# Two-product float32 attention on eight cores: the last pair of heads gets its sums by squares, later transfers and an earlier shift

## The chip, the cores and the metric

The kernel runs on the 8 cores of one Trainium2 chip, every core with its own rows of the result and no exchange between cores. The metric is the device time of the slowest core in microseconds (us). Before the change it is 394.01 us, the median of three runs (393.75 to 394.02).

## The reference

```python
q = (x @ Wq).reshape(h, n, d)      # h = 8 heads, n = 2048 rows, d = 256
k = (x @ Wk).reshape(h, n, d)
v = (x @ Wv).reshape(h, n, d)
a = jnp.einsum('hnd,hmd->hnm', q, k) * scale
a = a + spatial_encoding + edge_encoding        # both are adj
mask = spatial_encoding == 0.0
a = jnp.where(mask, -1000000.0, a)
a = jax.nn.softmax(a, axis=-1)
a = jnp.where(mask, 0.0, a)
out = jnp.einsum('hnm,hmd->hnd', a, v)
out = out.transpose(1, 0, 2).reshape(n, h * d)
x = _layernorm(x + out @ Wout, axis=-1)
```

The reshape of a (2048, 2048) product to (8, 2048, 256) cuts it by rows: head h works with rows 256h to 256h+255 of x, which is why one head's keys are 8 blocks of 256 columns of Wk. Core c holds rows c, c+8, and so on of the result, 256 queries of every head.

## The kernel before, in words

Every float32 matmul is made of three float32r products of a high and a low part (`product`, lines 728 to 732): low times high, high times low, high times high. The high part is written by ScalarE (a rounding copy), the low part is the difference, by VectorE or GpSimd. Where this text says a half is split, these two instructions are meant: line 650 on ScalarE and line 558 on GpSimd or line 1003 on VectorE for an operand loaded from DRAM, line 668 and lines 592 or 1097 for probabilities, lines 655 and 1009 for products that come back from PSUM, lines 706 and 1139 for the accumulated output.

The work is cut into 4 pairs of heads (p) times 4 groups (u), 16 steps s = 4p + u. In a step TensorE makes `g` (queries times Wk, four banks), `s` (scores, four banks), and for the step four earlier, t = s - 4, `t` (the transfer: x rows times probabilities, `xr` and `pt`, two banks for each head: `("t", t, h, dc)`) and `o` (the weighing with Wv, four blocks of six matmuls `("o", t, dc, m)` that accumulate in `ot_acc`). The five PSUM banks of `ring` are handed round in the order of BANK_NO. TensorE waits on `bank_free`, which counts the banks that VectorE has emptied, and the others on `bank_full`.

The order of the work is one hand-written list, ITEMS, made by `schedule` (lines 130 to 213). Each engine walks the same list and picks out what is its own, so a move in the list moves an item on every engine that has a part in it. SyncE walks LOADS and puts its small exchanges (`exchanges`, line 471) between the loads by their place in ITEMS.

Around the end of a pair, in the last step of pair 3 (s = 15, t = 11), the order before is: four `g`, two transfers of head 0, the split of `("xr", 6)`, the scores, the fold of the running maximum (line 1041), the two transfers of head 1, the fold of the exponentials' sums on GpSimd (line 585), the item `sums` of pair 2 (four transposes of `running_sum` by TensorE, line 944, into a ring bank and a VectorE reduction, line 1102), the split of `("xr", 7)`, the item `top` (four transposes of `running_max`, line 944, then on VectorE the reduction of line 1053, the four-element maximum with `floor` of line 1056 and the copy of line 1057 that spreads it over `running_max`), `denom` (lines 1125 to 1133), two weighing blocks, `shift` (four transposes of the spread maximum into `shift_row`), and then the subtractions `cut` (line 1092), exponentials (line 660) and splits of step 12, among the last two weighing blocks and `ot`. `start` (line 872) does the first halves of three of the four outputs of pair 2, `out` the second halves (line 869). Then come the four transfers of step 12.

Pairs 0 and 1 (BLOCK_SUMS = 2) get their sums by squares instead: VectorE transposes `running_sum` in 32x32 squares (`turn`, line 1108), reduces them twice (`partial`, line 1115), SyncE stores `part_sum` and loads it back in quads (lines 475 to 485), and `denom` adds the quads (line 1123).

The copy of the maximum is ahead of the `shift` item: TensorE waits for `top_ready` before it transposes.

Of the kernel before, what the change touches and what calls it, by code (L numbers as in the profile page):

```python
# [20 lines left out]
KC = HIDDEN // P  # L21
TILES = ROWS // P
BANK = 512
PAIR = 2
PAIRS = HEADS // PAIR
GROUPS = BLOCKS // 2
STEPS = PAIRS * GROUPS
# [11 lines left out]
RING = 5  # L39
DMA_SCRATCH = 4096  # L40
WQ_HOME_FROM = 5
BLOCK_SUMS = 2
BLOCK_TOPS = (1, 2)
SQUARE = 32
SQUARES = PAIR * ROWS // SQUARE
# [16 lines left out]
BOTH = (0, 1)  # L62
# [7 lines left out]
def scores_of(s):  # L70

    items = []
    for kt in range(KC):
        items += [("s", s, kt, h) for h in range(PAIR)]
        if s % GROUPS or kt:
            items.append(("peak", s, kt, BOTH))
    return items


def cuts(s, *chunks):  # L80

    return [x for c in chunks for x in (("cut", s, c), ("exp", s, c))]


def halves(s, *chunks):

    return [x for c in chunks for x in (("hi", s, c), ("lo", s, c))]


def transfers(s, h):  # L90

    return [("t", s, h, dc) for dc in range(KC)]
# [7 lines left out]
def weighings(s):  # L100

    return [("o", s, dc, m) for dc in range(KC) for m in range(KC)]


def splits(*loads):

    return [("split", LOAD_NO[load]) for load in loads]
# [22 lines left out]
def schedule():  # L130

    items = prologue()
    for s in range(GROUPS, STEPS):
        p, u = divmod(s, GROUPS)
        t = s - GROUPS
        g, o = groups_of(s), weighings(t)
        if s > GROUPS and u == 0:
            items += [("q", p, 0), ("q", p, 1), ("denom", p - 2), ("spread", p - 1, BOTH)]
            items += splits(("wout", 2 * p - 3)) + [("cut", t, 0), ("out", p - 2, 0, 0), g[0], ("exp", t, 0)]
            items += [("cut", t, 1), ("out", p - 2, 0, 1), g[1]] + halves(t, 0) + [("cut", t, 2), ("exp", t, 1)]  # L140
            items += halves(t, 1) + [("cut", t, 3), g[2], ("exp", t, 2)] + halves(t, 2) + [("exp", t, 3), g[3]]
            items += halves(t, 3)
            items += [("out", p - 2, 1, i) for i in range(TILES)]
        elif s > GROUPS:
            items += g
        items += sums_of(t) + ([("arg", p - 1)] if u == 0 and p > 1 else [])

        tail = [("sumfold", p - 1), ("sums", p - 1)] if u == GROUPS - 1 else []
        by_blocks = u == GROUPS - 1 and p - 1 < BLOCK_SUMS
        if u == 0:  # L150
            moved = transfers(t, 0) + transfers(t, 1)
            items += [moved[0], ("cut", t + 1, 0)] + ([("byrow", p - 1)] if p - 1 in BLOCK_TOPS else [])
            items += [x for c in range(1, 4) for x in (moved[c], ("cut", t + 1, c))]
        else:
            items += transfers(t, 0)
        if s < STEPS - 1:
            late = transfers(t, 1) if u else []
            if by_blocks:
                items += [("sumfold", p - 1), ("turn", p - 1), late[0], ("partial", p - 1), late[1]]
            else:  # L160
                items += late + tail
            items += splits(("xr", 2 * p), ("xr", 2 * p + 1)) if tail else []
            if u == 0 and p > 1:
                items += splits(("wout", 2 * p - 2)) + (splits(("wout", 2 * p - 1)) if p == PAIRS - 1 else [])
            if u < GROUPS - 1:
                items += [("exp", t + 1, c) for c in range(4)]
            items += scores_of(s)
        else:
            items += splits(("xr", 2 * p)) + scores_of(s) + [("fold", p, BOTH)]
            items += transfers(t, 1) + tail + splits(("xr", 2 * p + 1))  # L170

        if u < GROUPS - 1:
            items += halves(t + 1, 0, 1, 2, 3) + o
            if u < GROUPS - 2:
                items += [("cut", t + 2, c) for c in range(4)]
            if p == 1:
                items += splits(("wv", 2 * u + 2), ("wv", 2 * u + 3))
                if u == 1:
                    items += splits(("wout", 0))
        elif s < STEPS - 1:  # L180
            items += [("fold", p, BOTH), ("turntop", p)] + splits(("xt", 2 * p + 2), ("xt", 2 * p + 3)) + [("parttop", p)]
            items += o[:3] + [("ot", p - 1, 0), o[3], ("ot", p - 1, 1)]
        else:
            items += [("top", p, BOTH), ("denom", p - 1)] + o[:2] + [("shift", p, BOTH)] + cuts(t + 1, 0)
            items += [("cut", t + 1, 1), o[2], ("cut", t + 1, 2), ("ot", p - 1, 0), ("exp", t + 1, 1), o[3],
                      ("cut", t + 1, 3), ("ot", p - 1, 1)]

    last = PAIRS - 1
    t = last * GROUPS
    outs = [[("out", p, h, i) for i in range(TILES) for h in range(PAIR)] for p in range(PAIRS)]  # L190
    items += [("start", last - 1), ("hi", t, 0), ("lo", t, 0), ("hi", t, 1), outs[last - 1][0], ("lo", t, 1), ("exp", t, 2)]
    items += [("hi", t, 2), ("exp", t, 3), outs[last - 1][1], ("lo", t, 2), outs[last - 1][2]] + halves(t, 3)
    for t in range(last * GROUPS, STEPS):
        o = weighings(t)
        a = transfers(t, 0) + transfers(t, 1)
        if t > last * GROUPS:
            a = [a[0], a[2], a[1], a[3]]
        if t == last * GROUPS:
            items += [("arg", last)]
            for c in range(4):  # L200
                items += [a[c], ("cut", t + 1, c)] + ([("exp", t + 1, c - 1)] if c else [])
            items += [outs[last - 1][3], ("exp", t + 1, 3)] + halves(t + 1, 0, 1, 2, 3)
            items += splits(("wout", 2 * last), ("wout", 2 * last + 1)) + sums_of(t) + o
            items += [("cut", t + 2, c) for c in range(4)]
        elif t < STEPS - 1:
            items += [a[0], ("exp", t + 1, 0), a[1], ("exp", t + 1, 1), a[2], ("exp", t + 1, 2), ("hi", t + 1, 0), a[3]]
            items += [("lo", t + 1, 0), ("exp", t + 1, 3)] + halves(t + 1, 1, 2, 3) + sums_of(t) + o
            if t < STEPS - 2:
                items += [("cut", t + 2, c) for c in range(4)]
        else:  # L210
            items += sums_of(t) + a + [("sumfold", last)] + o[:3] + [("sums", last), ("ot", last, 0), ("denom", last),
                                                                     o[3], ("start", last), ("ot", last, 1)]
    return items + outs[last]
# [11 lines left out]
LAST_OT = (PAIRS - 1, KC - 1)  # L225
FILLER = ("out", PAIRS - 2, PAIR - 1, TILES - 1)
DVE_SUM = ("sum", STEPS - 1, KC - 1)
LOWS_ON = ["dve" if s == 0 or s >= (PAIRS - 1) * GROUPS else "pool" for s in range(STEPS)]
SPLIT_NO = {n: k for k, n in enumerate([x[1] for x in ITEMS if x[0] == "split"])}
assert sorted(SPLIT_NO) == list(range(len(LOADS)))  # L230
assert len(set(ITEMS)) == len(ITEMS)


def slice_of(heads):
# [9 lines left out]
def build(nc, first, operands, x_res, adj, out):  # L244
# [3 lines left out]
    with ExitStack() as ctx:  # L248
# [116 lines left out]

        def bank_of(x):
            return ring[:, BANK_NO[x] % RING, :]

        def raw_of(n):

# [356 lines left out]
        def _(pe):  # L727
# [119 lines left out]
            def weigh(x):  # L847
                s, dc, m = x[1:]
                p, u = divmod(s, GROUPS)
                if m == 0:  # L850
                    pe.wait_ge(bank_free, max(BANK_NO["t", s, h, dc] for h in range(PAIR)) + 1)
                if s == dc == m == 0:
                    pe.wait_ge(masked_ready, 1)
                if p and u == 0 and dc == 0:
                    pe.wait_ge(ot_ready, (p - 1) * KC + m + 1)
                for b in range(2):
                    if p == 0 and dc == 0 and m == 0:
                        wait_for_split(pe, LOAD_NO["wv", 2 * u + b])
                    col = (2 * u + b) * HIDDEN + m * P
                    last = product(ot_acc[:, m, :], lambda part: wv_split[:, part, dc, col:col + P],  # L860
                                   lambda part: tt[:, part, dc, b, :], u == dc == b == 0,
                                   u == GROUPS - 1 and dc == b == 1)
                if u == GROUPS - 1 and dc == 1:
                    last.then_inc(ot_full, 1)
# [122 lines left out]
        def _(dve):  # L987
# [56 lines left out]
            def find_top(x):  # L1044
# [4 lines left out]
                else:  # L1049
# [2 lines left out]
                dve.wait_ge(bank_full, BANK_NO[x] + 1)  # L1052
                nc.vector.tensor_reduce(maxima[:, own], bank_of(x)[:, 0:n * P].rearrange("p (a b) -> p a b", a=n),
                                        AX.X, ALU.max).then_inc(bank_free, 1)
                dve.wait_ge(bank_free, BANK_NO[x] + 1)
                settled(nc.vector.tensor_tensor(top[:, own], maxima[:, own], floor[:, own], ALU.max))
                nc.vector.tensor_copy(running_max[:, slice_of(heads), 0, :].rearrange("p h (i q) -> p h i q", i=TILES),
                                      top[:, own].rearrange("p (h i) -> p h i", i=TILES).unsqueeze(3).broadcast_to(
# [192 lines left out]
```

## Time and profile before

| what | us |
|---|---|
| median of three runs | 394.01 |
| the profiled execution, whole | 392.13 |
| its span, slowest core (core 5) | 390.3 |
| spans of the other cores | 387.6 to 388.8 |
| TensorE busy in the span | 383.7 (98%) |
| VectorE busy | 275.0 (70%) |
| GpSimd busy | 196.8 (50%) |
| ScalarE busy | 181.1 (46%) |

The span runs from the first to the last instruction on the slowest core. The rest of the execution's time, 1.83 us, lies around it. Busy time of TensorE counts matmuls whose ends overlap the next one, so 98% says that it has few gaps, not that each is at its peak. All cores show a mean granted clock of 0.995 to 1.000.

### The profile page before, as it was taken

The page shows a single profiled execution, that of the slowest core. Times are in us where ns is not written, and L with a number is a line of the kernel's source. Part 1 is how long each engine was busy: PE and PEld are TensorE (multiplying, and loading weights), DVE is VectorE, ACT ScalarE, POOL GpSimd, SP SyncE. Part 2 cuts the span into 40 slices and gives each one's busy share as a digit, 9 for nine tenths or more (in the row PEclk, how much of TensorE's full clock was granted, in tenths as well). Part 3 has the DMA queues.
Part 4 walks back from the last instruction along what each step waited for, and adds up shares of the span by engine and source line. Part 5 has one row for each costly group of instructions (what it writes and reads, how often), then busy time and mean ns, then how long its engine had stood idle before and what let it go on. Part 6 is the DMA issues. An engine that isn't in the chain of part 4 may idle for free.

```text
span 390.3 us, 4787 instructions; the slowest of 8 cores (387.6 to 390.3 us)
## 1 busy us (share of the span) xinstructions
PE 383.7 (98%) x1746; PEld 314.7 (81%) x1746; DVE 275.0 (70%) x405; ACT 181.1 (46%) x337; POOL 196.8 (50%) x133
## 2 busy tenths in 40 slices
PE   8999999999999999999999999999999999999995
PEld 5788887888888888788888888878888888888884
DVE  1699898956666687874857478786585749987545
ACT  1733317836163434834436233781615341776624
POOL 0395422693869621883663920589091843024360
PEclk9999999999999999999999999999999999999999
DMA  6922002210110221000000001210000001000000
GB/s 183 326 79 85 1 2 81 57 54 0 39 44 0 55 56 58 29 28 2 0 0 2 0 28 30 85 51 5 1 0 2 0 0 30 27 2 0 0 0 29
DMA packets 10470, 14.32 MB, mean 37 GB/s; under 512 B 3536, under 2 KB 4048, under 8 KB 10448
## 3 DMA queue, kind: packets, MB, share of 16 engines
q1 hardware_dynamic: 10304, 13.89, 12.0%
q8 instruction: 14, 0.23, 0.2%
q10 hardware_dynamic: 144, 0.13, 0.1%
q14 instruction: 8, 0.07, 0.1%
HBM read 13.72 MB, written 0.30 MB: 36 GB/s over the span
## 4 chain that ended last, share of the span: by engine, by line
PE 92%; ACT 3%; POOL 1%; DVE 1%; DMA 1%; issue 1%; POOLq 0%; ACTq 0%
PE ring L730 22%; PE ring L732 21%; PE ring L731 21%; PE ot_acc L730 7%; PE ot_acc L732 7%; PE ot_acc L731 7%; PE ring L738 2%; PE ring L869 2%; POOL pt L592 1%; DMA scores<-first 1%; ACT scores L660 1%; ACT pt L668 1%; PE ring L759 1%; DVE y L1159 0%; ACT gt L655 0%
## 5 line engine op out<-in xcount | busy, mean ns | idle before, releaser
L592 POOL TENSOR_TENSOR pt<-scores,pt 128x512 fp32r<-128x512 f32 x44 | 70.5, 1628 | 57.7 <-ACT pt L668 57.7
L1009 DVE SCALAR_TENSOR_TENSOR tt<-ring,tt 128x512 fp32r<-128x512 f32 x72 | 49.5, 689 | 31.9 <-ACT tt L655 31.4
L655 ACT ACTIVATE gt<-ring 128x512 fp32r<-128x512 f32 x56 | 33.0, 595 | 83.0 <-PE ring L732 81.4
L1009 DVE SCALAR_TENSOR_TENSOR gt<-ring,gt 128x512 fp32r<-128x512 f32 x56 | 38.2, 689 | 47.1 <-ACT gt L655 46.9
L655 ACT ACTIVATE tt<-ring 128x512 fp32r<-128x512 f32 x72 | 42.8, 599 | 57.0 <-PE ring L732 56.7
L580 POOL TENSOR_TENSOR running_sum<-running_sum,scores 128x1024 f32<-128x1024 f32 x23 | 55.2, 2400 | 12.1 <-DVE pt L1097 11.2
L1028 DVE TENSOR_TENSOR scores<-ring,bias 128x512 f32<-128x512 f32 x64 | 43.2, 689 | 13.3 <-PE ring L732 11.4
L730 PE MATMUL ring<-pt,xr 128*128 128x512 f32 x128 | 50.5, 394 | 0.2
L730 PE MATMUL ot_acc<-tt,wv_split 128*128 128x512 f32 x128 | 50.1, 391 | 0.0
L731 PE MATMUL ring<-pt,xr 128*128 128x512 f32 x128 | 49.9, 390 | 0.0
L732 PE MATMUL ring<-pt,xr 128*128 128x512 f32 x128 | 49.8, 389 | 0.0
L732 PE MATMUL ot_acc<-tt,wv_split 128*128 128x512 f32 x128 | 49.8, 389 | 0.0
L731 PE MATMUL ot_acc<-tt,wv_split 128*128 128x512 f32 x128 | 49.8, 389 | 0.0
L730 PE MATMUL ring<-qt,wk_split 128*128 128x512 f32 x124 | 48.5, 391 | 0.0
L731 PE MATMUL ring<-qt,wk_split 128*128 128x512 f32 x124 | 48.3, 390 | 0.0
L732 PE MATMUL ring<-qt,wk_split 128*128 128x512 f32 x124 | 48.3, 389 | 0.0
L730 PE MATMUL ring<-gt,xt 128*128 128x512 f32 x112 | 43.7, 390 | 0.0
L732 PE MATMUL ring<-gt,xt 128*128 128x512 f32 x112 | 43.6, 389 | 0.0
L731 PE MATMUL ring<-gt,xt 128*128 128x512 f32 x112 | 43.6, 389 | 0.0
L1092 DVE TENSOR_TENSOR scores<-scores,shift_row 128x512 f32<-128x512 f32 x64 | 41.0, 681 | 1.6 <-PE shift_row L944 1.4
L1035 DVE TENSOR_TENSOR running_max<-running_max,scores 128x1024 f32<-128x1024 f32 x24 | 40.5, 1688 | 0.8
L660 ACT ACTIVATE scores<-scores 128x512 f32<-128x512 f32 x64 | 37.4, 623 | 6.9 <-DVE scores L1092 6.8
(136 smaller groups left out, 606.7 us busy)
## 6 DMA issues: line engine op xcount, KB each, us to landing
raw<-operands SPq DMA_DIRECT2D x28, 256.0 KB, 2.7
scores<-operands SPq DMA_DIRECT2D x12, 256.0 KB, 6.9
bias<-adj SPq DMA_DIRECT2D x8, 256.0 KB, 9.2
scores<-first SPq DMA_DIRECT2D x2, 384.0 KB, 4.6
y<-x_res SPq DMA_DIRECT2D x1, 256.0 KB, 3.0
quad_sums<-part_rows SPq DMA_DIRECT2D x8, 2.0 KB, 2.0
out<-y ACTq DMA_DIRECT2D x1, 128.0 KB, 2.0
out<-y SPq DMA_DIRECT2D x1, 128.0 KB, 2.1
```

Source lines behind the costliest of these rows:

```text
L580: nc.gpsimd.tensor_tensor(running_sum[:, :, :, :], slots_of(s, 0) if first else running_sum[:, :, :, :], slots_of(s, kt), ALU.add).then_in ...
L592: nc.gpsimd.tensor_tensor(pt[:, c, 1, :], scores[:, chunk_slot(s, c), :], pt[:, c, 0, :].bitcast(F32), ALU.subtract).then_inc(pt_ready["po ...
L655: nc.scalar.activation(dst[0], src, ACT.Copy, scale=factor).then_inc(hi_ready, 1)
L660: nc.scalar.activation(scores[:, k, :], scores[:, k, :], ACT.Exp, scale=2.0).then_inc(exp_ready, 1)
L730: nc.tensor.matmul(dst, lhs(1), rhs(0), start=first, stop=False)
L731: nc.tensor.matmul(dst, lhs(0), rhs(1), start=False, stop=False)
L732: return nc.tensor.matmul(dst, lhs(0), rhs(0), start=False, stop=last)
L738: return nc.tensor.matmul(two(bank_of(("q", 0, m))), rows_of(LOAD_NO["wq", 0])[:, kc, m * P:(m + 1) * P], x_both, start=kc == 0, stop=kc = ...
L1009: nc.vector.scalar_tensor_tensor(out=dst[1], in0=src, scalar=factor, in1=dst[0].bitcast(F32), op0=ALU.mult, op1=ALU.subtract).then_inc(ban ...
L1028: nc.vector.tensor_tensor(scores[:, n, :], bank_of(x), bias[:, k, :], ALU.add).then_inc(bank_free, 1)
L1035: settled(nc.vector.tensor_tensor(running_max[:, hs, :, :], slots_of(s, 0)[:, hs] if first else running_max[:, hs, :, :], slots_of(s, kt)[ ...
L1092: nc.vector.tensor_tensor(two(scores[:, k, :]), two(scores[:, k, :]), row, ALU.subtract).then_inc(shifted, 1)
```

## The change

BLOCK_SUMS becomes 3, so pair 2 gets its sums by squares too. In step 15 one transfer of head 0, `("t", 11, 0, 1)`, is moved behind the scores, so that three transfers stand there. The last weighing block of step 14's `o` (that is `("o", 10, 1, 1)`) is moved behind the first transfer of step 15. The splits of xr 6 and xr 7 both stand behind the three transfers, next to each other. `shift` stands behind one weighing block instead of two, the low part of the last transfer is written behind the top's copy (`rest`), and `denom` goes to the end. `freed` corrects the two `bank_free` counts that this swaps. The first transfer of step 12 is put among the outputs of pair 2.

```diff
-BLOCK_SUMS = 2
+BLOCK_SUMS = 3
...
-        tail = [("sumfold", p - 1), ("sums", p - 1)] if u == GROUPS - 1 else []
-        by_blocks = u == GROUPS - 1 and p - 1 < BLOCK_SUMS
         if u == 0:
...
+        elif s < STEPS - 1:
+            items += transfers(t, 0)
         else:
-            items += transfers(t, 0)
+            moved = transfers(t, 0)
+            items += [("sumfold", p - 1), ("turn", p - 1), moved[0], ("partial", p - 1), weighings(t - 1)[-1]]
         if s < STEPS - 1:
             late = transfers(t, 1) if u else []
-            if by_blocks:
+            if u == GROUPS - 1:
                 items += [("sumfold", p - 1), ("turn", p - 1), late[0], ("partial", p - 1), late[1]]
+                items += splits(("xr", 2 * p), ("xr", 2 * p + 1))
             else:
-                items += late + tail
-            items += splits(("xr", 2 * p), ("xr", 2 * p + 1)) if tail else []
+                items += late
...
         else:
-            items += splits(("xr", 2 * p)) + scores_of(s) + [("fold", p, BOTH)]
-            items += transfers(t, 1) + tail + splits(("xr", 2 * p + 1))
+            late = transfers(t, 1)
+            items += scores_of(s) + [("fold", p, BOTH), late[0], moved[1], late[1]]
+            items += splits(("xr", 2 * p), ("xr", 2 * p + 1))

         if u < GROUPS - 1:
-            items += halves(t + 1, 0, 1, 2, 3) + o
+            items += halves(t + 1, 0, 1, 2, 3) + (o[:-1] if s == STEPS - 2 else o)
...
         else:
-            items += [("top", p, BOTH), ("denom", p - 1)] + o[:2] + [("shift", p, BOTH)] + cuts(t + 1, 0)
-            items += [("cut", t + 1, 1), o[2], ("cut", t + 1, 2), ("ot", p - 1, 0), ("exp", t + 1, 1), o[3],
-                      ("cut", t + 1, 3), ("ot", p - 1, 1)]
+            items += [("top", p, BOTH), o[0], ("shift", p, BOTH), ("rest", *late[1])] + cuts(t + 1, 0) + [o[1]]
+            items += cuts(t + 1, 1) + [("hi", t + 1, 0), ("cut", t + 1, 2), o[2], ("cut", t + 1, 3), ("lo", t + 1, 0)]
+            items += [("ot", p - 1, 0)] + halves(t + 1, 1) + [o[3], ("exp", t + 1, 2), ("ot", p - 1, 1), ("denom", p - 1)]
...
-    items += [("start", last - 1), ("hi", t, 0), ("lo", t, 0), ("hi", t, 1), outs[last - 1][0], ("lo", t, 1), ("exp", t, 2)]
-    items += [("hi", t, 2), ("exp", t, 3), outs[last - 1][1], ("lo", t, 2), outs[last - 1][2]] + halves(t, 3)
+    items += [("start", last - 1)] + halves(t, 2) + [transfers(t, 0)[0], ("exp", t, 3)] + outs[last - 1][:2]
+    items += halves(t, 3) + outs[last - 1][2:3]
...
-                items += [a[c], ("cut", t + 1, c)] + ([("exp", t + 1, c - 1)] if c else [])
+                items += a[c:c + 1] * (c > 0) + [("cut", t + 1, c)] + ([("exp", t + 1, c - 1)] if c else [])
...
+LATE_FREE = ("t", (PAIRS - 1) * GROUPS - 1, PAIR - 1, KC - 1)
+LAST_TOP = ("top", PAIRS - 1, BOTH)
...
+        def freed(x):
+            return BANK_NO[x] + 1 + (x == LATE_FREE) - (x == LAST_TOP)
...
-                    pe.wait_ge(bank_free, max(BANK_NO["t", s, h, dc] for h in range(PAIR)) + 1)
+                    pe.wait_ge(bank_free, max(freed(("t", s, h, dc)) for h in range(PAIR)))
...
-                dve.wait_ge(bank_free, BANK_NO[x] + 1)
+                dve.wait_ge(bank_free, freed(x))
```

## Rows read from the trace of the kernel before

**Rows 1.** The page, part 4: the chain that ended last, share by engine.
```profile
PE 92%; ACT 3%; POOL 1%; DVE 1%; DMA 1%; issue 1%; POOLq 0%; ACTq 0%
```
**Rows 2.** Timeline of TensorE, 328 to 332 us: start us, us, line, tile, shape, count.
```profile
328.07 0.60 PE L944 MATMUL ring<-ident,running_sum 128*128 128x128 f32 x4
328.50 0.60 PE L944 MATMUL ring<-ident,running_max 128*128 128x128 f32 x4
...
330.47 0.39 PE L730 MATMUL ot_acc<-tt,wv_split 128*128 128x512 f32 x1
...
331.84 0.60 PE L944 MATMUL shift_row<-ident,running_max 128*128 128x128 f32 x4
```
**Rows 3.** The same timeline, 335 to 344 us: outputs and transfers.
```profile
335.05 0.40 PE L869 MATMUL ring<-wout_split,gt 128*128 128x256 f32 x2
...
336.00 1.01 PE L869 MATMUL ring<-wout_split,gt 128*128 128x256 f32 x4
...
337.56 0.40 PE L730 MATMUL ring<-pt,xr 128*128 128x512 f32 x1
...
343.11 0.88 PE L869 MATMUL ring<-wq_split,gt 128*128 128x256 f32 x6
343.82 0.40 PE L730 MATMUL ot_acc<-tt,wv_split 128*128 128x512 f32 x1
```
**Rows 4.** Timeline of VectorE, 327 to 333 us: fold, top, copy, first cuts.
```profile
327.63 0.69 DVE L1041 TENSOR_TENSOR running_max<-running_max 128x512 f32<-128x512 f32 x1
...
330.11 0.68 DVE L1053 TENSOR_REDUCE maxima<-ring 128x4 f32<-128x512 f32 x1
330.82 0.16 DVE L1056 TENSOR_TENSOR top<-maxima,floor 128x4 f32<-128x4 f32 x1
331.02 0.43 DVE L1057 COPY running_max<-top 128x512 f32<-128x512 f32 x1
...
332.55 1.88 DVE L1092 TENSOR_TENSOR scores<-scores,shift_row 128x512 f32<-128x512 f32 x3 [0.60 <-PE shift_row L944]
```
**Rows 5.** Timelines of ScalarE and GpSimd, 328 to 330 us: the split of xr 7.
```profile
328.76 0.62 ACT L650 ACTIVATE xr<-raw 128x512 fp32r<-128x512 f32 x1
...
329.46 1.28 POOL L558 TENSOR_TENSOR xr<-raw,xr 128x512 fp32r<-128x512 f32 x1 [5.62 <-ACT xr L650]
```
**Rows 6.** Timelines where a reduction, and a shift, waited only for their producer.
```profile
380.57 0.60 PE L944 MATMUL ring<-ident,running_sum 128*128 128x128 f32 x4
381.21 0.69 DVE L1102 TENSOR_REDUCE exp_sum<-ring 128x4 f32<-128x512 f32 x1 [1.35 <-PE ring L944]
...
60.56 0.43 DVE L1057 COPY running_max<-top 128x512 f32<-128x512 f32 x1
...
61.05 0.66 PE L944 MATMUL shift_row<-ident,running_max 128*128 128x128 f32 x4 [0.16 <-DVE running_max L1057]
```
**Rows 7.** Timelines of VectorE and GpSimd, 28 to 33 us: instructions that overlap.
```profile
28.20 1.29 POOL L558 TENSOR_TENSOR wk_split<-scores,wk_split 128x512 fp32r<-128x512 f32 x1
28.26 2.31 DVE L1035 TENSOR_TENSOR running_max<-scores 128x1024 f32<-128x1024 f32 x1
...
31.21 0.42 DVE L1014 TENSOR_SCALAR masks<-bias 128x512 bf16<-128x512 f32 x1
31.70 1.17 POOL L563 TENSOR_TENSOR bias<-bias,masks 128x512 f32<-128x512 f32 x1 [2.22 <-DVE masks L1014]
32.14 1.02 DVE L1014 TENSOR_SCALAR masks<-bias 128x512 bf16<-128x512 f32 x1
```
**Rows 8.** Groups by line (busy us, mean ns), and the page's DMA issues: sums by squares.
```profile
L1115 DVE TENSOR_REDUCE part_sum<-running_sum 128x8 f32<-128x256 f32 x4 | 1.5, 410 | 0.0
...
L1108 DVE STREAM_TRANSPOSE running_sum<-running_sum 128x512 f32<-128x512 f32 x2 | 1.4, 702 | 0.0
...
L1123 DVE TENSOR_REDUCE exp_sum<-quad_sums 128x4 f32<-128x16 f32 x2 | 0.4, 186 | 0.1
...
quad_sums<-part_rows SPq DMA_DIRECT2D x8, 2.0 KB, 2.0
```

More of the change, by code:

```diff
@@ L231 @@
 assert len(set(ITEMS)) == len(ITEMS)
+assert BANK_NO[LAST_TOP] == BANK_NO[LATE_FREE] + 1
 def slice_of(heads):
```

## The prediction

> **What bounds the kernel now.** I read the spans by core first (one core is about 2 us longer than the rest, at the same clock), then the chain that ended last [rows 1]: nine tenths of it is TensorE, and what is not TensorE is mostly at the ends of the pairs. So a time is won here only by taking matmuls away or closing a gap between them. Then I walked TensorE's timeline through the end of pair 2. Up to 328.07 it runs without a gap. From there to 343.82, where step 12's weighing begins, there are two things to see. First, four transposes of the sums take 0.43 us, from 328.07 to 328.50 [rows 2]. Second, the 18 output matmuls between 335.05 and 337.56 take 2.51 us, where six packed ones take 343.82 - 343.11 = 0.71 [rows 3]: 18 should take 2.13, so 0.38 us is a wait, and the row of four that last 1.01 us shows where. The transfers behind them take 343.11 - 337.56 = 5.55 us for 24 matmuls, where six take 331.84 - 330.47 = 1.37 [rows 2, 3]: 24 make 5.48, so 0.07 us more is lost. After 343.82 TensorE has no gap again, and every later item hangs on it, so what the stretch gains or loses arrives at the end in full.
>
> **Part by part.**
>
> *The weighing block and the transfer that trade places around the last scores.* Six matmuls go behind six others. TensorE has the same work up to 328.07, and the last scores and everything of VectorE that hangs on them come one block, 1.37 us, earlier. Cost nothing: all producers of these items were ready a microsecond or more ahead. The fold of the maximum, which ended at 327.63 + 0.69 = 328.32 [rows 4], ends near 326.95. That matters, since the top's transposes wait for it and would now come at 328.07.
>
> *Sums by squares.* TensorE loses four transposes: minus 0.43 [rows 2]. VectorE loses a reduction and gains a transpose of 0.70, two reductions of 0.41 and one of 0.19 [rows 8]. The first three lie ahead of the last scores, where VectorE is waiting for TensorE half the time; without that cover they would cost at most 1.5 us. GpSimd's fold is moved ahead, into time in which it was idle. SyncE gets one store and four loads, 2.0 us to landing each [rows 8], some 16 us before `denom` wants them. Only the two loads of wout queue behind them and behind the later split of xr 6, and those are wanted more than 10 us later. Cost nothing.
>
> *Top.* Its transposes start at 328.07 instead of 328.50, and the one weighing block behind them ends 330.47 - 328.50 = 1.97 later, at 330.04 [rows 2]. TensorE then wants to do the shift, where before it had a second block to do and arrived at 331.84, well after the copy's end at 331.02 + 0.43 = 331.45 [rows 2, 4]. So the copy's end now sets TensorE's wait. Its chain: a reduction that waits only for the transposes starts 381.21 - 380.57 = 0.64 after the first of them [rows 6], at 328.71. The four-element maximum comes 330.82 - 330.11 = 0.71 later, at 329.42, and the copy 0.20 behind that, at 329.62 [rows 4]. Undisturbed it ends at 330.05, and TensorE starts 61.05 - 60.99 = 0.06 later [rows 6], at 330.11: a wait of 0.07 us.
>
> *The splits.* This is the step that I think decides. Before, only xr 7 was split behind the last transfer: ScalarE at 328.76, GpSimd from 329.46 to 330.74 [rows 5]. The copy came at 331.02 and met nothing. Now xr 6 takes that place and xr 7 follows at once on GpSimd, from about 330.7 to 332.0. The copy, 1.40 us earlier than before, starts at 329.62, inside GpSimd's instruction for xr 6, which has a lead of 0.16 us. What do the rows say of such a meeting? VectorE's mask instruction, as long as the copy (0.42) when GpSimd is idle, takes 1.02 when it starts 0.44 us into a GpSimd instruction. It ends at 33.16, which is 0.29 after GpSimd's end at 32.87 [rows 7]. The running maximum, with two inputs in SBUF, started 0.06 us after GpSimd and ended at 30.57, 1.08 after GpSimd's end at 29.49 [rows 7]. So the later one stands still until the other is done. I take that for the copy: it ends at 330.74 + 0.29 = 331.03, and TensorE shifts at 331.09, a wait of 1.05 us. The bounds are 0.07 us, if the copy is not held at all, and 2.3 us (see the second rival). I take the value nearest to the mask's row, since the copy has one input, both sides in SBUF, and the mask's length.
>
> *Behind the shift.* The cuts start 332.55 - 331.84 = 0.71 behind the shift [rows 2, 4], as before, and are no longer late for TensorE: exponentials and the splits of chunks 0 and 1 now run beside three weighing blocks. The transfer among the outputs gives the second `ot` low part the 1.4 us that it lacked. I let both losses go: minus 0.38 and minus 0.07 [rows 3]. What is late next is the low part of chunk 3. From the shift, TensorE reaches the half transfer that wants it after 335.05 - 331.84 + 1.37 (three blocks) + 1.06 (nine output matmuls) + 1.37 + 1.06 + 1.37 + 0.68, about 10.1 us. VectorE, by full-size instructions every 0.60 us [rows 4], 0.8 for `denom` and its waits for ScalarE, is done after about 10.0. That is cover without slack: nothing in my sum, up to 0.3 us in the range. `denom` at the end of the list has only output additions behind it. The changed semaphore counts cost nothing.
>
> *Sum.* -0.43 - 0.38 - 0.07 + 1.05 = +0.17 us. The profiled execution of 392.13 us (span 390.3) would take 392.3. The median of 394.01 is 1.9 us above that execution, and the same 0.17 gives 394.2. About 0.2%, 0.8 us, is what a measurement of this kernel can tell from no change.
>
> The Trainium skill, SBUF — State Buffer, section "Who interferes with whom", says that VectorE in a 2-port mode, or with two SBUF inputs against a GpSimd instruction that reads SBUF, shares one port pair with GpSimd under an exclusive lock: who issues first keeps it for the whole instruction. This rule speaks against the change; in the rows of the mask and the running maximum the trace agrees.
>
> **The rivals.**
>
> *The copy is not held: 393.2.* Then the wait is 0.07 and the sum -0.43 - 0.38 - 0.07 + 0.07 = -0.81 us, just at the edge of what can be told. For it: the copy's source is four values spread by a zero step, not a full tile as the mask's, and ScalarE could come later with the split of xr 6 than I have it, so that the copy is first. Against it: at 0.43 us for 512 columns it goes as fast as the mask, and GpSimd's lead is 0.16 us, where 0.06 was enough [rows 7]. ScalarE's and VectorE's two chains both start from the same matmul. Chance 0.22.
>
> *The four-element maximum is held as well: 395.5.* It has two inputs in SBUF, as the running maximum has. I put it at 329.42 and GpSimd's start at 329.46: it decides by 0.04 us. If GpSimd is first, the maximum stands still until 330.74, the copy cannot start before about 330.95, and by then GpSimd is in the split of xr 7, to about 332.0. The copy ends near 332.3 and the shift starts near 332.35, a wait of 2.3 us. The sum is -0.88 + 2.3 = +1.4 to +1.5 us. For it: the running maximum lost with 0.06 us [rows 7], and two splits now stand back to back. Against it: by the rows it is first, if narrowly. Chance 0.20.
>
> By the page's rule a VectorE instruction of any size with two SBUF inputs is held; no row here shows one of four elements, and if that holds, this rival depends on the 0.04 us alone.
>
> *VectorE or another engine becomes the bound behind the shift, or a gap stays among the outputs:* 0.3 us on top, 394.5, if the 0.1 us of slack at chunk 3 is not there. I hold this inside my forecast's own range. What I have not seen, of either sign: 0.10.
>
> **How the numbers follow.** My forecast, the copy held once, has 0.48 and gives 394.2, its own range 393.9 to 394.6 (the median's scatter of 0.1 below, 0.3 of the late low part above). Not held is 393.2, held twice is 395.5. To leave out no more than 2 in 10 the range must reach both: 393.1 to 395.5. Faster by over 0.2%, that is below 393.2: 0.13 from the first rival, which lies at that edge, and 0.05 unseen, 0.18. Slower, above 394.8: 0.20, 0.02 of the forecast's tail and 0.03 unseen, 0.25. The same: 0.57.
>
> **What would show it.** In the changed kernel's timeline: the `running_sum` transposes behind the transfers gone; the top's transposes directly behind the last transfer; the copy of line 1057 over 1.3 us long, ending 0.29 us after GpSimd's first xr split; TensorE idle for about 1 us ahead of the `shift_row` transposes. The output matmuls before and behind the first transfer of step 12 should be packed, nine in 1.06 us each. From the first top transpose to step 12's weighing I expect 15.9 us, 0.2 more than the 343.82 - 328.07 = 15.75 of before. If the copy takes 0.43, the first rival is right. If the maximum of line 1056 lasts over 1 us, the second is. If the wait at the shift is as I say but the stretch is longer, the low part of chunk 3 or the outputs are what I got wrong. A difference ahead of 328.07 would mean that the first parts were not free.

## The result and the profile after

The changed kernel takes 395.93 us (median of six, 395.31 to 397.48), the kernel before 394.01 in the same comparison: a ratio of 1.0065 with a 95% interval from 1.0046 to 1.0084. It is slower, and 0.43 us beyond the upper end of my range.

What the change does to the time is decided between the top's transposes and step 12's weighing. I call this the stretch: from the first transpose behind the last transfer of step 11 to the first `ot_acc` matmul of step 12. It was 343.82 - 328.07 = 15.75 us before [rows 2, 3]. The timeline of TensorE in the changed kernel, slowest core (line numbers are 9 higher than before):

```profile
330.17 0.60 PE L953 MATMUL ring<-ident,running_max 128*128 128x128 f32 x4
330.52 0.47 PE L739 MATMUL ot_acc<-tt,wv_split 128*128 128x512 f32 x1
...
331.76 0.40 PE L741 MATMUL ot_acc<-tt,wv_split 128*128 128x512 f32 x1
334.39 0.66 PE L953 MATMUL shift_row<-ident,running_max 128*128 128x128 f32 x4 [2.24 <-DVE running_max L1066]
...
339.01 0.40 PE L878 MATMUL ring<-wout_split,gt 128*128 128x256 f32 x2
...
340.09 0.40 PE L739 MATMUL ring<-pt,xr 128*128 128x512 f32 x1
...
341.48 0.52 PE L878 MATMUL ring<-wout_split,gt 128*128 128x256 f32 x3
...
342.55 0.40 PE L739 MATMUL ring<-pt,xr 128*128 128x512 f32 x1
...
347.44 0.48 PE L739 MATMUL ot_acc<-tt,wv_split 128*128 128x512 f32 x1
```

The `running_sum` transposes are gone. The nine output matmuls on each side of the first transfer of step 12 take 1.08 and 1.07 us, so they are packed. But TensorE is idle for 2.24 us ahead of the shift, waiting for the copy, and the stretch is 17.27 us. VectorE and GpSimd in the same microseconds:

```profile
330.88 0.69 DVE L1062 TENSOR_REDUCE maxima<-ring 128x4 f32<-128x512 f32 x1 [0.55 <-PE ring L953]
331.60 1.26 DVE L1065 TENSOR_TENSOR top<-maxima,floor 128x4 f32<-128x4 f32 x1
332.89 1.45 DVE L1066 COPY running_max<-top 128x512 f32<-128x512 f32 x1
```

```profile
331.56 2.50 POOL L567 TENSOR_TENSOR xr<-raw,xr 128x512 fp32r<-128x512 f32 x2 [11.92 <-ACT xr L659]
```

The maximum of four elements, 0.16 us before [rows 4], takes 1.26, and the copy, 0.43 before, takes 1.45. GpSimd's two splits run through both. All eight cores show these durations within 0.02 us.

A second thing comes behind it on some cores. On core 0 the same stretch takes 18.83 us, as its TensorE timeline shows:

```profile
331.70 1.11 PE L953 MATMUL shift_row<-ident,running_max 128*128 128x128 f32 x4 [2.24 <-DVE running_max L1066]
332.46 0.78 PE L739 MATMUL ot_acc<-tt,wv_split 128*128 128x512 f32 x1
333.04 0.63 PE L740 MATMUL ot_acc<-tt,wv_split 128*128 128x512 f32 x1
333.46 0.63 PE L741 MATMUL ot_acc<-tt,wv_split 128*128 128x512 f32 x1
```

The windows of that core (busy us and counts by engine, then granted clock, DMA share, GB/s):

```profile
332.00:338.00 6.00, 6.00 (x24) 4.96 (x23) 4.08 (x8) 3.04 (x6) 0.24 (x1) 0.75 0.16 60
338.00:344.00 6.00, 6.00 (x37) 5.16 (x36) 5.40 (x14) 3.70 (x7) 0.00 (x0) 1.00 0.00 1
```

Matmuls that follow each other every 0.23 us on core 7 come every 0.42 to 0.43 here. A mean grant of 0.75 over six microseconds is half of them at 1.2 GHz instead of 2.4. The lower level begins on this core as TensorE starts again behind the idle time, on other cores and in other executions up to 1.3 us later, and costs 1.5 to 1.6 us. Three of the eight cores (0, 2 and 4, with stretches of 18.83 to 18.89 us) show it, the others not. The slowest core of this execution, core 7, is one of the others. The Trainium skill, TensorE: Matmul & The Clock Gate, section "Part 1: The HAM clock gate (the "warmup" mystery)", says that 1.2 GHz is the level of an idle TensorE and that activity releases it; the trace agrees on those three cores (on core 0 a grant of 0.75, then of 1.00).

The two profiled executions differ by 3.8 us on the slowest core (394.1 against 390.3). The stretch is 1.52 of it. Another 2.10 lies ahead of it (330.17 against 328.07), and 0.2 behind it. What lies ahead is not the work that the change moved. Core 7 was granted less of the clock early on, as its windows show:

```profile
14.00:34.00 20.00, 20.00 (x84) 16.52 (x83) 17.32 (x25) 10.93 (x21) 14.86 (x12) 0.90 0.54 168
34.00:50.00 16.00, 16.00 (x69) 13.21 (x68) 11.79 (x17) 4.65 (x9) 8.09 (x7) 0.94 0.00 1
```

In the kernel before the grant was 1.00 in those microseconds. In a later execution of the changed kernel (the second of the two told of near the end of the next section) it was 1.00 there too, and the stretch began at 325.6 to 326.6 on all eight cores. In the kernel before it began at 325.4 to 326.6 on seven cores; only core 5, whose rows stand above, was later (328.07).

In many executions of the experiments some cores ran at a lower clock for long; where a ratio is not given, I compare the mean span of the cores whose mean grant was at least 0.9895, with its standard error, against the same mean of the kernel before, timed beside it.

### The profile page after: what moved, and what is told of

Its sections match the earlier page's. It is cut to its first block, busy times and chain, and to the rows that moved or that the text cites. A ratio compares the mean times of both kernels' runs of the same rounds, so it can differ in the third digit from the quotient of the medians.

```text
span 394.1 us, 4786 instructions; the slowest of 8 cores (391.4 to 394.1 us)
## 1 busy us (share of the span) xinstructions
PE 385.2 (98%) x1742; PEld 315.9 (80%) x1742; DVE 277.3 (70%) x408; ACT 181.1 (46%) x337; POOL 196.7 (50%) x133
## 4 chain that ended last, share of the span: by engine, by line
PE 91%; ACT 3%; DVE 2%; POOL 1%; DMA 1%; issue 1%; POOLq 0%; ACTq 0%; DVEq 0%
PE ring L739 22%; PE ring L741 21%; PE ring L740 21%; PE ot_acc L739 7%; PE ot_acc L741 7%; PE ot_acc L740 7%; PE ring L878 2%; PE ring L747 2%; POOL pt L601 1%; DMA scores<-first 1%; ACT scores L669 1%; ACT pt L677 1%; PE ring L768 1%; DVE running_max L1066 0%; DVE y L1168 0%
## 5 line engine op out<-in xcount | busy, mean ns | idle before, releaser
L739 PE MATMUL ring<-qt,wk_split 128*128 128x512 f32 x124 | 49.0, 395 | 0.0
L741 PE MATMUL ring<-qt,wk_split 128*128 128x512 f32 x124 | 48.8, 393 | 0.0
L740 PE MATMUL ring<-qt,wk_split 128*128 128x512 f32 x124 | 48.8, 393 | 0.0
```

What stands on the lines that cost most here:

```text
L739: nc.tensor.matmul(dst, lhs(1), rhs(0), start=first, stop=False)
L740: nc.tensor.matmul(dst, lhs(0), rhs(1), start=False, stop=False)
L741: return nc.tensor.matmul(dst, lhs(0), rhs(0), start=False, stop=last)
```

## The experiments

My theory after reading the traces: the two splits hold the maximum and the copy in turn, the order of maximum and first split is decided by 0.04 us, and TensorE's idle time then brings its clock down. The rivals: the chain of the maximum is too long by itself; the loss is elsewhere; the lower clock has another cause.

**Both splits behind the copy.**

```diff
+                if LOADS[n] == ("xr", 6):
+                    pool.wait_ge(top_ready, PAIRS)
                 wait_for_hi(pool, n)        # GpSimd, ahead of the low part
```

> The changed kernel with both of GpSimd's xr splits waiting for the copy of the maximum (top_ready). Theory A, the two splits hold VectorE's four-element maximum and its copy in turn: the maximum takes 0.16 us again and the copy 0.43, TensorE's idle time ahead of the shift falls from 2.24 us to about 0.13, the stretch from the first top transpose to step 12's weighing from 17.27 to 15.16 us, and the time is about 0.6 us below the kernel before, near 393.4, with no core at the lower clock behind the shift. Rival B, the chain of the maximum is simply longer than one weighing block and GpSimd has no part in it: idle time of over 1 us stays and the time stays within 0.5 us of the changed kernel's. Rival C, the loss is elsewhere (squares, queue of SyncE, low part of chunk 3): idle time falls, but the time stays over 394.5.

The timeline of core 3, all engines:

```profile
325.80 0.60 PE L955 MATMUL ring<-ident,running_max 128*128 128x128 f32 x4
326.50 0.69 DVE L1064 TENSOR_REDUCE maxima<-ring 128x4 f32<-128x512 f32 x1 [0.55 <-PE ring L955]
327.23 0.17 DVE L1067 TENSOR_TENSOR top<-maxima,floor 128x4 f32<-128x4 f32 x1
327.43 0.43 DVE L1068 COPY running_max<-top 128x512 f32<-128x512 f32 x1
...
327.91 0.66 PE L955 MATMUL shift_row<-ident,running_max 128*128 128x128 f32 x4
327.93 2.55 POOL L569 TENSOR_TENSOR xr<-raw,xr 128x512 fp32r<-128x512 f32 x2 [12.63 <-DVE running_max L1068]
```

Both are short again, the shift comes 2.11 us behind the top's transposes instead of 4.22, and the stretch is 15.16 us on all cores (15.15 to 15.18), as expected. The spans of cores at full clock are 388.02 +- 0.15 against 388.55 +- 0.09. Rivals B and C are out: with the splits moved, the timeline shows no wait ahead of the shift, and the spans are below those of the kernel before. The medians (411.06 against 411.48) tell too little, so I ran it again:

> The same kernel as the first experiment (both xr splits behind the copy), timed again beside the kernel before and the changed kernel. The stretch was 15.16 us there against 15.75 before, so 0.6 us (0.15%) below the kernel before, and 2.1 us or more below the changed kernel.

Stretch 15.15 to 15.17 again; the medians tell as little (410.91 against 411.71), the spans are 388.23 +- 0.14 against 388.47 +- 0.09. The two comparisons give 0.5 and 0.2 us for the expected 0.6; the second alone is inconclusive. Against the changed kernel, timed beside this one (391.22 +- 0.30, below), it is 3.0 us less, where I expected 2.1 or more.

**Only the second split behind the copy** (the same two lines with `("xr", 7)`).

> The changed kernel with only the split of xr 7 waiting for the copy. Theory A: the split of xr 6 still holds the maximum (1.25 us), the copy then finds GpSimd idle (0.43 us), so TensorE is idle for about 1.2 us ahead of the shift instead of 2.24, the stretch takes 16.3 us, the time is about 0.5 us above the kernel before. Rival B: as long as in the changed kernel, 2.2 us idle. If the lower clock behind the shift comes from the length of the idle time, fewer than 3 of 8 cores show it.

```profile
327.23 1.28 POOL L569 TENSOR_TENSOR xr<-raw,xr 128x512 fp32r<-128x512 f32 x1 [11.91 <-ACT xr L661]
327.27 1.26 DVE L1067 TENSOR_TENSOR top<-maxima,floor 128x4 f32<-128x4 f32 x1
328.56 0.43 DVE L1068 COPY running_max<-top 128x512 f32<-128x512 f32 x1
...
329.05 0.66 PE L955 MATMUL shift_row<-ident,running_max 128*128 128x128 f32 x4 [1.22 <-DVE running_max L1068]
```

This is core 3, where the stretch is 16.26; on the five others that came to the shift at the full clock it is 16.24 to 16.27. Each split holds one instruction and is worth 1.0 to 1.1 us of TensorE's time. Spans 389.22 +- 0.17, 0.7 us over the kernel before, and no core lost the clock behind the shift.

**The first split 0.1 us later.**

```diff
                 wait_for_hi(pool, n)
+                if LOADS[n] == ("xr", 6):
+                    nc.gpsimd.memset(spare[:, :], 0.0)
```

> The changed kernel with one GpSimd memset of 128x1 (about 0.1 us) ahead of the split of xr 6, so that this split starts 0.1 us later, behind the four-element maximum's start instead of 0.04 us ahead of it. Theory A with who comes first deciding: the maximum takes 0.16 us, the copy is held once, by the split of xr 6, and takes about 1.4 us, idle time ahead of the shift about 1.2 us, the stretch 16.2 us, time about 0.5 us above the kernel before: 0.1 us of delay on GpSimd gives 1.0 us back. Rival: who is first by 0.04 us decides nothing, the maximum is held all the same, idle time 2.3 us, time as the changed kernel's or 0.1 above.

Core 5:

```profile
348.44 0.10 POOL L569 MEMSET spare<- 128x1 f32 x1 [11.87 <-ACT xr L662]
348.50 2.73 POOL L570 TENSOR_TENSOR xr<-raw,xr 128x512 fp32r<-128x512 f32 x2
348.50 0.17 DVE L1068 TENSOR_TENSOR top<-maxima,floor 128x4 f32<-128x4 f32 x1
348.70 1.39 DVE L1069 COPY running_max<-top 128x512 f32<-128x512 f32 x1
```

The split starts in the same hundredth as the maximum, loses to it, and holds only the copy; the stretch is 16.12 us on six cores. The other two were at the lower clock ahead of the top: there the reduction came at 0.80 us instead of 0.71, the split was first and both were held (1.20 and 1.45). Mean span 389.16 +- 0.28, 0.6 us over the kernel before.

**VectorE's wait moved.** Where did my 0.64 us go wrong?

```diff
-            def fold_max(heads):
+            def fold_max(p, heads):
                 hs = slice_of(heads)
+                if p == PAIRS - 1:
+                    dve.wait_ge(masked_arg_ready, p)
...
-                else:                                      # in find_top
-                    dve.wait_ge(masked_arg_ready, x[1])
...
-                    fold_max(x[2])
+                    fold_max(x[1], x[2])
```

> The changed kernel, with VectorE's wait for masked_arg_ready moved from ahead of the maximum's reduction to ahead of the fold. My prediction put the reduction 0.64 us behind the first top transpose, it came at 0.71, and GpSimd's split was first by 0.04. If the second wait instruction made the 0.07 us: reduction at 0.64, four-element maximum at 1.36, ahead of the split at 1.39, so it is not held (0.16 us), the copy is held once, idle time about 1.1 us, stretch 16.2. If not: all as in the changed kernel, 2.24 and 17.27.

Core 5:

```profile
325.47 0.60 PE L953 MATMUL ring<-ident,running_max 128*128 128x128 f32 x4
326.11 0.69 DVE L1062 TENSOR_REDUCE maxima<-ring 128x4 f32<-128x512 f32 x1 [0.48 <-PE ring L953]
326.83 0.16 DVE L1065 TENSOR_TENSOR top<-maxima,floor 128x4 f32<-128x4 f32 x1
326.86 2.71 POOL L567 TENSOR_TENSOR xr<-raw,xr 128x512 fp32r<-128x512 f32 x2 [11.88 <-ACT xr L659]
327.03 1.39 DVE L1066 COPY running_max<-top 128x512 f32<-128x512 f32 x1
```

The reduction comes at 0.64, the maximum 0.03 us ahead of the split, and it is not held: idle time 1.02, stretch 16.04 to 16.07 on all eight cores. The mean span is 389.08 +- 0.19 against 388.47 +- 0.09. One wait, satisfied long before, 0.07 us: that was the whole distance between my forecast and the second rival.

**Both waits moved.**

> The changed kernel with both edits that helped: GpSimd's xr splits wait for the copy, and VectorE's wait for masked_arg_ready stands ahead of the fold. The reduction comes 0.64 us behind the first top transpose instead of 0.71, nothing is held, and the shift starts at 2.04 instead of 2.11. Stretch 15.09 us, 0.66 below the 15.75 of the kernel before, so 0.6 to 0.7 us (0.17%) below it in time. If the 0.07 us is lost again in another place, 15.16 and 0.6.

Stretch 15.07 to 15.09 us, shift at 2.04. Here the times are clear: 390.12 against 390.87 median, ratio 0.9981 (0.9967 to 0.9995), spans 387.87 +- 0.05 against 388.42 +- 0.04. This version is faster than the kernel before. It was not timed beside the changed kernel, but its stretch is 2.2 us shorter than that one's.

**The squares alone**, in the kernel before:

```diff
-BLOCK_SUMS = 2
+BLOCK_SUMS = 3
...
+        elif s < STEPS - 1:
+            items += transfers(t, 0)
         else:
-            items += transfers(t, 0)
+            first = transfers(t, 0)
+            items += [("sumfold", p - 1), ("turn", p - 1), first[0], ("partial", p - 1), first[1]]
...
-            items += transfers(t, 1) + tail + splits(("xr", 2 * p + 1))
+            items += transfers(t, 1) + splits(("xr", 2 * p + 1))
```

> The kernel before with BLOCK_SUMS = 3 alone (turn and partial around the first transfer of step 15, all other items where they were). If the four transposes are worth their 0.43 us by themselves: 0.4 us below the kernel before. My reckoning from the timeline of before: the top's transposes would come at 328.07, but the fold of the maximum ends at 328.32, so about 0.3 us of it goes into a new wait of TensorE ahead of the top's transposes, and the time is 0.1 us below the kernel before, no difference that can be told. The maximum is held by the split of xr 7, but the second weighing block covers it: no idle time ahead of the shift.

Core 1, TensorE and VectorE:

```profile
325.55 0.39 PE L735 MATMUL ring<-pt,xr 128*128 128x512 f32 x1
326.18 0.63 PE L947 MATMUL ring<-ident,running_max 128*128 128x128 f32 x4 [0.24 <-DVE running_max L1044]
...
341.53 0.40 PE L733 MATMUL ot_acc<-tt,wv_split 128*128 128x512 f32 x1
```

```profile
325.34 0.69 DVE L1044 TENSOR_TENSOR running_max<-running_max 128x512 f32<-128x512 f32 x1
...
327.93 0.56 DVE L1059 TENSOR_TENSOR top<-maxima,floor 128x4 f32<-128x4 f32 x1
```

From the last transfer's end (325.78) to step 12's weighing it takes 15.75 us, what it took with the four transposes. Their 0.43 us turned wholly into a wait for the fold. Spans 388.64 +- 0.17 against 388.55: nothing gained. The maximum, held by one split for 0.56 us, is covered by the second weighing block.

**The shift behind two blocks again** (`o[1]` ahead of `shift` in the changed kernel).

> The changed kernel with the shift behind two weighing blocks again, GpSimd's splits as in the change. Theory A: the maximum and the copy are held as before (1.25 and 1.45 us) and the copy ends at the same 4.17 us, but 1.38 of the wait is covered by the second block: idle time 0.9 to 1.0 us instead of 2.24. The cuts now have one block less ahead of the outputs, so TensorE waits 0.1 to 0.4 us for the low part of chunk 1 or the output's low part: stretch 16.0 to 16.3 us against 17.27, some 0.3 to 0.6 us above the kernel before, and no core with the lower clock behind the shift. Rival: the wait only moves behind the shift in full, stretch 17.2.

Idle time 0.90 to 0.92 us, stretch 16.62 to 16.64, 0.3 more than the upper end of what I expected: 0.45 us is lost between the shift and the outputs, where only two blocks stand now, and 0.22 among the first nine outputs. Ratio to the kernel before 1.0025 (1.0008 to 1.0043), spans 389.45 +- 0.07 against 388.42. So the early shift made the hold expensive, but did not make it.

**TensorE busy in the wait.**

```diff
+                    for _ in range(10 * (x[1] == PAIRS - 1)):
+                        nc.tensor.matmul(shift_row[:, :], wk_split[:, 0, 0, 0:P], wk_split[:, 0, 0, 0:BANK],
+                                         start=True, stop=True)
                     pe.wait_ge(top_ready, ...)
```

> The changed kernel, with ten more matmuls of 128x512 by TensorE into shift_row ahead of the shift's wait (their results are overwritten by the shift), 2.27 us of work in a wait of 2.40. The wait for the copy stays. Theory D, the lower clock that 3 of 8 cores show behind the shift comes from TensorE's idle time: no core shows it, the stretch takes 17.3 us on all of them, and the time is on average some tenths to 1 us below the changed kernel. Rival: the clock falls for another reason (what the whole chip draws): some cores show it all the same, with a stretch of 18.9 us.

No core shows the lower clock behind the shift, and all eight stretches are 17.29 to 17.34. Spans 390.31 +- 0.17: 0.9 +- 0.35 us less than the changed kernel's below, with ten matmuls more.

**The changed kernel again, twice.**

> The changed kernel itself, beside the others: idle time of 2.24 us ahead of the shift on all cores, stretch 17.27, or 18.9 on cores where the clock falls behind it; the share of such cores tells how often that is.

> The changed kernel itself, timed beside the kernel before in many rounds. Stretch 17.27 us on cores at the full clock behind the shift and 18.87 where the clock falls. If the wait alone were the loss, 1.5 us above the kernel before; since the slowest core of eight is measured and about half the cores showed the lower clock, I expect 2.5 to 3.1 us (0.7%).

In the first, cores 2 and 4 of the six that came to the shift at full clock had 18.87 us, the others 17.26 to 17.28; spans 391.22 +- 0.30 against 388.47. In the second, cores 1, 2, 4, 6 and 7 had 18.76 to 18.87, the others 17.27 to 17.29. There the ratio is 1.0077 (1.0052 to 1.0103), near 3.0 us, which is 1.52 plus about 1.6, and the slowest core of the profiled execution (core 4) is one that lost the clock.

**The same idle time from another wait** (in the kernel with both waits moved, TensorE also waits for xr 7's split ahead of the shift).

> The kernel with both waits moved (stretch 15.09 us, copy never held), with one more wait of TensorE ahead of the shift, for GpSimd's split of xr 7. Nothing is held on VectorE, but TensorE is idle for about 2.6 us (shift at 4.65 us instead of 2.04). Theory D, the lower clock follows TensorE's idle time whatever its cause: some cores show it behind the shift (1.6 us more), the others a stretch of 17.7. Rival, it needs the contention of GpSimd and VectorE: no core shows it.

Core 4:

```profile
330.88 1.09 PE L955 MATMUL shift_row<-ident,running_max 128*128 128x128 f32 x4 [2.71 <-POOL xr L569]
331.62 0.78 PE L741 MATMUL ot_acc<-tt,wv_split 128*128 128x512 f32 x1
332.19 0.63 PE L742 MATMUL ot_acc<-tt,wv_split 128*128 128x512 f32 x1
```

The copy took 0.43, yet four cores (0, 3, 4, 6) had 19.17 to 19.33 and four 17.69 to 17.70. Ratio 1.0107 (1.0088 to 1.0126). So the clock falls behind such an idle time also where nothing is held on VectorE. By idle time, over all runs, these cores of those that came to the shift at the full clock lost it behind the shift: none of 8 where TensorE was kept busy, none of 28 at 0.90 to 1.23 us, 10 of 22 at 2.24, 4 of 8 at 2.71. Of the six that came to it at 0.81 of the clock, one of four lost it at 1.96 to 2.00 us and none of two at 0.94. The counts are small, and what picks the cores is not shown.

## Why the prediction was wrong

- *Where it is decided* was right: the split of xr 6 and 7 beside the top's chain, on GpSimd and VectorE, and the wait ahead of the shift. Moving the splits alone takes 2.11 us of TensorE's time back.
- *The step that failed* is the start of the top's reduction. I took it for "a reduction that waits only for the transposes" and put it 0.64 us behind the first of them [rows 6]. It came at 0.71, because ahead of this reduction, and not of the one whose row I took, VectorE also steps through a wait for `masked_arg_ready`. So the maximum came 1.43 us behind the first transpose, not 1.35, and GpSimd's split, at 1.39 as I had it [rows 5], was first. My forecast (copy held once) fell to the second rival (both held), which I had given 0.20 and priced at +1.4 to +1.5; the stretch grew by 1.52. My range ended at that rival's own 395.5 and left nothing above it. The run with the wait moved gives my forecast's case nearly to the number: idle 1.02 against 1.05 us.
- *The price of being held* was right: the copy in that run ends 0.29 us behind the split, as the mask ended 0.29 behind [rows 7]. GpSimd's first instruction there takes 1.27 of the 2.71 us, from 326.86 to 328.13, and the copy ends at 328.42.
- *The term that was missing* is the clock. I priced 2.3 us of idle TensorE at 2.3 us. On about half of the cores it costs 1.5 to 1.6 us more, and the slowest of eight is the metric: in the last timing of the changed kernel the loss is 3.0 us, not 1.5. In the comparison that gave the result it is 1.92, of which the stretch explains 1.52 (394.01 + 1.52 = 395.5, the end of my range). Whether the clock behind the shift makes the other 0.4 is not shown: in the profiled execution the three cores that lost it ended at 392.9 to 393.4 us, ahead of core 7, which kept it there. Of the kernel before I have from that comparison only the trace of the execution of 392.13 us, not one of those near its median. A sign of the missing term stood in the trace of before, and I overlooked it. No TensorE wait of this length stands there between matmuls, but behind the last matmul the clock falls to 1.2 GHz: on core 7 1.9 us after its end at 383.2, on core 0 2.4 us after it, on core 3 only 5.1 us. The last matmuls of core 7, and its windows:

```profile
382.56 0.64 PE L869 MATMUL ring<-wq_split,gt 128*128 128x256 f32 x4
```

```profile
383.00:385.00 2.00, 0.20 (x2) 0.00 (x0) 1.74 (x7) 1.60 (x7) 0.00 (x0) 1.00 0.00 0
385.00:387.00 2.00, 0.00 (x0) 0.00 (x0) 0.47 (x2) 0.41 (x1) 0.00 (x0) 0.52 0.31 111
```

- *The four transposes, minus 0.43*: true in the whole, where the scores come one block earlier and the fold is ready; alone the edit is worth nothing. The rows had said that the fold would eat most of it [rows 2, 4]; in the expectation above I put 0.3 of the 0.43 at that, and it was all of it.
- *The outputs, minus 0.38 and 0.07*: the outputs are packed. The low part of chunk 3 costs a gap of 0.06 us, inside the range that I left it. With nothing held, I reckoned 0.81 us of gain; the run with both splits behind the copy has 0.59 (15.75 - 15.16). Of the difference 0.07 is the reduction. The other 0.15 lies behind the shift: 0.05 in that gap, 0.02 in the outputs (1.07 each against my 1.06), and the rest I have not placed.
- *The first parts cost nothing* was right: at a grant of 1.00 the stretch begins at 325.6 to 326.6 us in the changed kernel and at 325.4 to 326.6 on seven cores of the kernel before.

## What to carry to other kernels

When work moves earlier, list what other engines run at its new time, not only what it waits for: a 0.16 us instruction with two SBUF inputs cost more than one microsecond because a GpSimd instruction had started 0.04 us ahead of it. Where two chains start from one event and meet within 0.05 us, put an explicit order between them (here one wait on GpSimd for `top_ready`) instead of working out who is first. Price a wait of TensorE by its length and by the clock behind it, and look at the end of the trace, where TensorE stops, for what its clock does then.

## What the hardware showed that I had not expected

A VectorE instruction on 128x4 elements is held until a GpSimd instruction of 1.28 us ends (1.26 us instead of 0.16). The Trainium skill, SBUF — State Buffer, section "Who interferes with whom", says that a VectorE instruction with two SBUF inputs contends with a GpSimd instruction that reads SBUF, and that "Issue order, not op shape, decides who blocks." Here the trace agrees: 1.26 us when GpSimd is 0.04 us ahead, 0.16 when it is 0.03 behind.

A satisfied wait in front of an instruction that then waits for TensorE adds 0.07 us (0.64 against 0.70 to 0.71 on all cores at the full clock, both with and without contention). And 2.24 us without a matmul brought 1.2 GHz on 10 of 22 cores, where 0.90 to 1.23 us brought it on none of 28.
